# Attention and feed-forward on eight cores: waits in another order, and the keys' second part behind the flag

### Which function is being tuned?

```python
x = x + attention(layernorm(x))       # (4, 1024, 128), 16 heads of 8 channels
x = x + ffn(layernorm(x))             # hidden 512
def attention(x):
    q, k, v = x * rotation, x * entangle, x      # per head and channel
    return softmax(q @ k.T / sqrt(8)) @ v
def ffn(x):
    h = bitlinear(x, w_fc) + gate * (x @ v.T @ fast_b.T @ u.T)
    return bitlinear(relu(h) ** 2, w_proj)
```

### What does the change do?

In five places waits that stand ahead of one instruction are written in another order, or one of them is moved behind an instruction. The second part of the first group's keys, 384 columns on VectorE, is made after the flag instead of before the reduction of the bounds. No computation is added or left out.

```diff
@@ ScalarE, ahead of the exponentials
+            act.wait_ge(s_clear, 1)
             act.wait_ge(s_bias, 1)
-            act.wait_ge(s_clear, 1)
             for n, (first, banks, at, columns, scored) in enumerate(EXPS):
                 act.wait_ge(s_S, scored)
@@ TensorE
+            pe.wait_ge(s_sq, 2)
             pe.wait_ge(s_hw, 1)
-            pe.wait_ge(s_sq, 2)
             for t in range(TILES):
                 last = nc.tensor.matmul(sums_ps[:, H * t:H * (t + 1)], squares[:, P * t:P * (t + 1)], head_w[:, :],
...
+            pe.wait_ge(s_bound, 1)
             pe.wait_ge(s_ident_bf, 1)
-            pe.wait_ge(s_bound, 1)
             nc.tensor.matmul(bounds_ps, bounds[:, :].to_broadcast([P, P]), ident_bf[:, :], start=True, stop=True).then_inc(s_bb, 1)
+            pe.wait_ge(s_k0, 1)
             pe.wait_ge(s_q0, 1)
-            pe.wait_ge(s_k0, 1)
             score_quad(0, Q0).then_inc(s_S, 1)
...
-            pe.wait_ge(s_k0, 2)
+            pe.wait_ge(s_flag, 1)
             pe.wait_ge(s_xc[0], 1)
             pe.wait_ge(s_xc[1], 1)
             pe.wait_ge(s_factors, 2)
-            pe.wait_ge(s_flag, 1)
             general = pe.value_load(flag[0:1, 0:1])
+            pe.wait_ge(s_k0, 2)
             score_quad(1, Q0).then_inc(s_S, 1)
...
             warm_up(WARM_UP[1], o_bank)
-            pe.wait_ge(s_q0, 2)
             for jt in range(AHEAD - 1, TILES - 1):
                 pe.wait_ge(s_E, FIRST_EXPS[jt] + 1)
+                if jt + 1 == AHEAD:
+                    pe.wait_ge(s_q0, 2)
@@ VectorE
             first_keys(0, slice(0, P))
-            first_keys(0, slice(P, OWN))
             dve.wait_ge(s_bb, 1)
             nc.vector.tensor_reduce(bmax[:, :], bounds_ps, AX_X, ALU.max).then_inc(s_bmax, 1)
             dve.wait_ge(s_bmax, 1)
             nc.vector.tensor_scalar(flag[:, :], bmax[0:1, :], SHIFT_LIMIT, None, ALU.is_gt).then_inc(s_flag, 1)
+            first_keys(0, slice(P, OWN))
             ch.link(nc.vector.tensor_scalar(bneg[:, :], bmax[:, :], -1.03, -1e-3, ALU.mult, ALU.add))
```

### What does the profiler show before the change?

How to read it: one execution, slowest core, us unless ns; L and a number is a source line. 1 busy time by engine, 2 the same in 40 slices (tenths; PEclk the granted TensorE clock), 3 DMA queues, 4 the chain that set the end, 5 groups by cost and what they waited for, 6 DMA issues and landing times.

```text
span 84.1 us, 1890 instructions; the slowest of 8 cores (83.1 to 84.1 us)
## 1 busy us (share of the span) xinstructions
PE 76.1 (91%) x781; PEld 35.8 (43%) x781; DVE 38.6 (46%) x114; ACT 69.3 (82%) x69; POOL 19.8 (24%) x40
## 2 busy tenths in 40 slices
PE   2997788799999999999978899999999999999960
PEld 1323432123233442261323555645545556567850
DVE  4698999999940000002002089500415605629550
ACT  1957927999999999999999999999998997901620
POOL 5549021065699994000000000000000000000030
PEclk9999999999999999999999999999999999999999
DMA  0829200098897974000000000000000000000004
GB/s 3 233 23 179 89 0 12 0 101 160 172 160 152 144 183 70 0 4 0 0 8 0 0 0 0 8 0 0 0 8 0 0 0 8 0 0 0 0 0 125
DMA packets 3803, 3.87 MB, mean 46 GB/s; under 512 B 1472, under 2 KB 2896, under 8 KB 3792
## 3 DMA queue, kind: packets, MB, share of 16 engines
q1 hardware_dynamic: 3360, 3.39, 22.2%
q10 hardware_dynamic: 432, 0.33, 1.3%
HBM read 1.09 MB, written 0.26 MB: 16 GB/s over the span
## 4 chain that ended last, share of the span: by engine, by line
PE 56%; ACT 22%; DVE 7%; DMA 5%; POOL 2%; issue 2%; PEldq 1%; SPq 0%; DVEq 0%; PEld 0%; ACTq 0%
PE psum L639 26%; ACT E L490 22%; PE psum L620 9%; PE psum L558 8%; DMA X<-in_x 5%; PE psum L682 5%; PE psum L685 3%; POOL rstd L417 2%; PE psum L655 2%; PE psum L671 1%; DVE o_sb L1006 1%; PE psum L678 1%; DVE K L900 1%; DVE XT L892 1%; DVE XN L831 1%
## 5 line engine op out<-in xcount | busy, mean ns | idle before, releaser
L490 ACT ACTIVATE E<-psum 128x1536 f32<-128x1536 f32 (+3 forms) x47 | 55.0, 1297 | 1.3 <-PE psum L620 0.9
L639 PE MATMUL psum<-E,V 128*32 128x256 f32 (+1 forms) x440 | 33.8, 420 | 0.6 <-DVE o_sb L1006 0.5
L639 PEld LDWEIGHTS psum<-E,V 128*32 128x32 f32 x440 | 11.3, 109 | 13.6 <-issue 6.1
L620 PE MATMUL psum<-QT,KT 32*128 32x256 f32 (+1 forms) x160 | 15.6, 360 | 0.6 <-ACT E L490 0.6
L620 PEld LDWEIGHTS psum<-QT,KT 32*128 32x128 f32 x160 | 8.4, 182 | 15.4 <-ACT E L490 12.0
L453 POOL TENSOR_TENSOR y<-projected,X 128x256 f32<-128x256 f32 x1 | 0.7, 729 | 47.9 <-ACT projected L502 47.9
L513 PE MATMUL psum<-warm 128*128 128x512 bf16 x18 | 6.6, 540 | 1.8 <-DVE warm L801 1.5
L558 PE MATMUL psum<-Q_with_shift,K 32*128 32x512 f32 x48 | 6.8, 639 | 0.8 <-ACT E L490 0.6
L1034 DVE COPY low_rank<-psum 128x512 f32<-128x512 f32 x1 | 0.7, 692 | 13.6 <-PE psum L661 13.6
L1006 DVE COPY o_sb<-psum 128x256 f32<-128x256 f32 (+1 forms) x3 | 1.5, 514 | 9.4 <-PE psum L639 9.4
L490 ACT ACTIVATE E<-psum,shift_all 128x512 f32<-128x512 f32 (+1 forms) x4 | 4.1, 1116 | 1.9 <-PEq L723 1.9
(11 more groups left out here) (112 smaller groups left out, 76.9 us busy)
## 6 DMA issues: line engine op xcount, KB each, us to landing
KT<-KS SPq DMA_DIRECT2D x6, 256.0 KB, 4.6
QT<-QS SPq DMA_DIRECT2D x6, 128.0 KB, 4.7
X<-in_x SPq DMA_DIRECT2D x2, 128.0 KB, 3.7
X<-in_x ACTq DMA_DIRECT2D x2, 128.0 KB, 3.9
w_fc<-in_L_ffn_w_fc SPq DMA_DIRECT2D x1, 256.0 KB, 3.9
w_proj<-in_L_ffn_w_proj SPq DMA_DIRECT2D x1, 256.0 KB, 4.9
out<-y SPq DMA_DIRECT2D x1, 128.0 KB, 1.8
out<-y SPq DMA_DIRECT2D x1, 64.0 KB, 1.7
```

Of the source, the lines that this page charges most:

```text
L490: nc.scalar.activation(E[:, at:at + banks, columns], scores[:, :, columns], ACT.Exp, bias=shift_all[:, 0:1] if n < UNSHIFTED else 0.0).the ...
L620: last = nc.tensor.matmul(bank(bank_of(s))[:, width * i:width * (i + 1)], KT[rows, g - 1, P * jt:P * (jt + 1)], QT[rows, g - 1, P * q[0]:P ...
L639: last = nc.tensor.matmul(o_bank[VW * h:VW * (h + 1), columns], V[:, jt, HG * g + h, :], E[:, at, width * i + of_unit.start:width * i + of ...
```

### How long did it take before?

| | us |
|---|---|
| median of 3 runs | 86.05 |
| lowest, highest | 85.8, 86.09 |
| profiled execution, its own time | 85.78 |
| its span on the slowest core | 84.1 |
| TensorE busy | 76.1 (91%) |
| ScalarE busy | 69.3 (82%) |
| VectorE busy | 38.6 (46%) |
| GpSimd busy | 19.8 (24%) |

### Did it help?

Faster: a run takes 0.66% less time than it did.

| | before | after |
|---|---|---|
| median, us | 85.98 (12 runs) | 85.31 (12 runs) |
| lowest, highest, us | 85.41, 86.67 | 84.84, 87.95 |
| profiled execution, its own time, us | 85.78 | 85.61 |
| its span on the slowest core, us | 84.1 | 83.9 |

The ratio of after to before is 0.9934, with a 95% interval of 0.991 to 0.9959: 0.66% faster, or about 0.57 us of 85.98. The 87.95 us belongs to an execution in which the four cores of one die ran at a granted clock near 0.94; the ratio leaves it out.

What follows compares the result with a forecast made beforehand. The prediction took the kernel to be bound, where the change acts, by a chain of small steps ending in the first exponential; 0.08 + 0.05 + 0.07 + 0.08 = 0.28 us off 86.05 gave 85.77 us, range 85.40 to 86.15.

Steps and rivals of the forecast that it cites:

- The direction and the place: Opening, ahead of the first exponential: small steps shorten, and the gain reaches the end almost whole; 0.50 for faster by over 0.3%.
- The size: Whole kernel: the terms 0.08 + 0.05 + 0.07 + 0.08 sum to 0.28 us of 86.05, some 0.3%.
- the start of the reduction: VectorE, without the keys' second part: perhaps 0.05 us earlier, 0.05 more from TensorE's earlier product; counted as 0.08 us.
- The wait written first rides on the instruction: Ahead of the first exponential: the last-written wait stood in its own instruction, the first-written rode on the work.
- the flag's load: TensorE: the load loses the separate wait of 0.05 us at line 715, 0.07 us with its gap.
- the release of the first exponential: ScalarE, ahead of the first exponential: in the new order the release rides on the instruction, winning 0.05 us.
- The gap ahead of the third tile's scores: Ahead of the third tile's scores: the gap of 0.14 us shrinks by about 0.08 us.
- The head sums win nothing: Head sums: the swapped waits win nothing, as VectorE is busy until its reduction starts.
- What was delayed had room: Shift: 0.42 us later, to about 12.2, before the exponential at 13.03; the flag's load still hides the keys' second part.
- The side of a slower kernel: Whole kernel: a chance of 0.12 for slower by over 0.3%.

### Why was the prediction right, and where its sum was short?

**The main cause.** The opening, from ScalarE's first square to the scores of the third tile, went from 7.33 to 6.82 us in the median of the cores, and the 68.23 us behind it stayed as they were. Of these 0.51 us, 0.23 are the earlier reduction of the spread bounds on VectorE, which no longer stands behind the second key product; 0.15 are the waits from the flag to the first exponential, 0.09 the wait ahead of the third tile's scores. The other 0.04 or 0.05 lie in how long TensorE's branch took, and it is open whether they belong to the change. The measured time fell by 0.66% (0.41 to 0.90%), about 0.57 us. With the order of the waits alone the opening was 0.33 us shorter and the kernel took 85.51 us; with the key product's place alone the opening was 0.14 us shorter and the kernel took 85.61 us; 0.08 us needs both.

**The direction and the place: right.** The forecast was 85.77 us, faster, from small steps ahead of the first exponential, with the gain carried almost whole to the end. It was, to 0.01 us in the median of the cores. The time itself came out lower than forecast: 85.31 us lies just under the range of 85.40 to 86.15. That range was laid around a median of 86.05 us from 3 runs, and 86.05 times the measured ratio is 85.48.

**The size: about half of what came.** The sum was 0.28 us; the traces show 0.51, of which 0.47 between cores whose branch took equally long. The term that was mis-sized is the first one, the start of the reduction: 0.08 us was counted, and it started 0.84 us after the reduction ahead of it before and 0.61 us after it now, 0.23 us earlier. Before, TensorE's product ended at 11.02 and the reduction started at 11.21, and the prediction expected only about 0.05 of those 0.19 us back, as if the rest were the way of a signal from one engine to the other. The kernel after shows 0.04 us for that way (11.23 to 11.27; the end of a product is modelled in the profile, in the same way in both traces). The trace of before had a way of this size too, 0.03 us: from the flag's end on VectorE, 11.53 + 0.15 = 11.68, to TensorE's queue at 11.71. So some 0.15 us were VectorE's own queue, in which the second key product stood. The earlier product of TensorE gave 0.08, where another 0.05 was named and the two together were entered as 0.08. With only the waits reordered, TensorE's product ended 0.08 us earlier and the reduction started no earlier (0.84 us again); with only the key product moved, the reduction came 0.15 us earlier.

**The wait written first rides on the instruction: right for the exponential and for the flag's load.** This was read from a record on ScalarE's queue, 740 ns long before and 38 ns after. It is that of line 488, where the last of the exponential's three waits is written; the first and the second, lines 484 and 485, have no record on any core of the six kernels. On TensorE the flag's wait can be followed. Written last, at line 715 before, it has a record of 51 ns, which starts 0.03 us after the flag's end (11.71 against 11.68), and the load starts another 11.82 - 11.71 = 0.11 us later. Written first, at line 711 after, it has none, and it is the load itself that starts 0.03 us after the flag's end (11.77 against 11.59 + 0.15 = 11.74). With nothing but the flag's wait put back to the last place, the load of the flag started 0.29 us after the flag instead of 0.18. The sum had 0.07 for that wait (0.11 measured), and 0.05 for the release of the first exponential, which now starts 12.94 - 12.85 = 0.09 us after the release's instruction instead of 13.03 - 12.90 = 0.13: 0.04 us. The two add to 0.15 where 0.12 was counted. The 0.11 us is what a separate wait cost here when the last signal came through it.

**The gap ahead of the third tile's scores: right.** 0.08 us was counted; it went from 0.14 to 0.04 us in the chain, and 0.09 in the medians.

**The head sums win nothing: right.** The prediction had VectorE busy until its first reduction. TensorE's weight load for the sums came 0.07 us earlier (1.25 us after the first square's start instead of 1.32, medians of the cores), and the reduction started 1.84 us after it before and after, tight on the query product ahead of it.

**What was delayed had room: right.** The shift came 0.66 us after the flag instead of 0.24, by the 0.42 us that were estimated for it, and the exponential still waited for TensorE's release. The load of the flag, from 11.77 for 0.49 us, hid the key product, from 11.68 for 0.48 us, but only because the wait for it went behind the load: with that wait left in place the load waited 0.60 us after the flag, the opening took 7.50 us, and the kernel 86.14 us, slower than before by 0.35% (0.01 to 0.70%).

**The side of a slower kernel: it did not come.** The forecast left a chance of 0.12 for slower by over 0.3%; from the third tile's scores to the end it took 68.23 us before and after, and the measured ratio is 0.9934. Nor did the load lose a record, as the prediction had it: both kernels show two separate wait records of 51 ns ahead of the flag's load. What went is the record between the flag's end and the load.

**What stays open.** The time from flag to first exponential comes in two steps 0.10 us apart: 1.40 or about 1.50 before, 1.25 or about 1.35 after. Like with like, the waits gave 0.15 us. But before two cores of eight had the short step, after it four, and that is the other 0.05 us of the 0.20 in the medians. The step is in TensorE's branch on the flag: its record on the queue lasts 0.35 us on the cores with the short step and 0.45 us on the others. With the waits alone reordered six cores had the short one, with the key product alone moved three, with that product moved and its wait left ahead of the load four, and with the flag's wait put last again four. What makes a branch short or long, and whether the change has a part in it, one execution of each kernel can't say.

### What carries over to other kernels?

Where several waits stand ahead of one instruction on a critical chain, look which signal comes last, and write its wait first; here each such place gave 0.04 to 0.11 us, and the head sums, where VectorE was busy until its reduction, gave nothing (1.84 us from the first square to the reduction before and after). Where an engine on the chain starts tight on work that the chain doesn't need, compare its start with the end of what it truly waits for, using a signal's way measured elsewhere in the same trace (0.04 us here), and not the gap itself. And when work is moved behind a step, move the wait for it behind the same step: left in place it turned a gain into 0.17 us of loss.

### What did the runs show of the hardware?

There are fewer separate wait records than waits. The flag's load had five waits before, and four now; the trace shows two separate records ahead of it in both kernels (lines 714 and 715 before, 713 and 714 after), and ScalarE's first exponential has three waits and one record. Whether one record held several waits, or a wait that was long met was left out, was not tested. Either way, one wait fewer does not have to mean one instruction fewer, which was assumed when the flag's load was costed: not their number but whose signal they waited for made the time.

A record of such a wait on ScalarE's queue can last hundreds of nanoseconds: 629 to 740 ns on the eight cores before, and 801 to 907 ns on seven of them with the product moved and its wait left, against 38 ns on all eight of the kernel after. It does not cover all of the waiting. Before, it started at 12.2 us, as the first tile's scores ended (11.05 + 1.14 = 12.19), and ended with the release, so it may start only when the scores' signal is there and last until the release. The eighth core with the product moved and its wait left fits: its scores ended last, at 12.75 us, some 0.1 us behind the release, and the record was 38 ns. That is a reading of the times and was not tested by a run of its own. The two wait records ahead of the flag's load on TensorE's queue were 51 ns each, on all eight cores of every kernel, also where the queue had waited: before, line 714's started at 11.2 us and line 715's only at 11.71, behind the flag. So these 51 ns leave the waiting out, where the 740 ns on ScalarE's queue hold a part of it, and the length of such a record was no measure of the wait.
